# A fused transformer tower in fp32: moving set-up work between the engines ahead of the first attention group

## The edit

The root of `s2_bc` moves ahead of `queries(0, 0)` on ScalarE, and both halves of its reciprocal move ahead on VectorE. The copy of the transposed parameters goes from ScalarE to VectorE; the copies of `e_c` come later. ScalarE and VectorE write both halves of the last token unit, and GpSimd's four copies and the semaphore `last_copy` go; ScalarE does that unit in two parts with `queries(1, 0)` between them. TensorE gets one more and three more warm-up matmuls, and `both_patches(1)` runs ahead of `state_and_rows(0)`.

```diff
@@ -337,12 +337,6 @@
             nc.gpsimd.memset(bo2[:, :], 0.0).then_inc(fills, 1)
             nc.gpsimd.memset(gate[:, :, :], 0.0).then_inc(fills, 1)
             pool.wait_ge(fills, 6)
-            for j in range(2):
-                pool.wait_ge((t_act, t_dve)[j], NU)
-                for c in range(2):
-                    nc.gpsimd.tensor_copy(unit_rows(PAIRS - 1, 1, j, c, 1 - c), unit_rows(PAIRS - 1, 1, j, c, c)).then_inc(
-                        last_copy, 1)
-                    pool.wait_ge(last_copy, 2 * j + c + 1)
             add_states(1)
             pool.wait_ge(s2_done, 1)
             pool.wait_ge(w2_loaded, 16)
@@ -404,16 +398,16 @@
                 act.dma_start(dst[:, :, :], a.partition_broadcast(128)).then_inc(bc_loaded, 16)
             act.dma_start(br_sb[:, :], br.partition_broadcast(128)).then_inc(bc_loaded, 16)
 
-            def tokens(u):
+            def tokens(u, blocks=(0, 1)):
                 p, half = UNIT_PAIRS[u // 2], u % 2
                 act.wait_ge(tok_mm, 2 * u + 1)
-                for c in range(2):
-
-                    for dst in (c,) if u == NU - 1 else range(2):
+                for c in blocks:
+                    for dst in range(2):
                         last = nc.scalar.activation(unit_rows(p, half, 0, c, dst),
                                                     bank[unit_bank(u)][ROWS[c], 0:GT].rearrange("p (n v) -> p n v", n=4),
                                                     ACT.Copy)
-                last.then_inc(t_act, 1)
+                if blocks[-1] == 1:
+                    last.then_inc(t_act, 1)
 
             def queries(m, xx):
                 a = 2 * m + xx
@@ -476,28 +470,29 @@
             tokens(0)
             tokens(1)
             tokens(2)
+            act.wait_ge(bc_loaded, 48)
+            act.wait_ge(fills, 2)
+            nc.scalar.activation(s2_bc[:, :, :], s2_bc[:, :, :], ACT.Sqrt, bias=eps_bn[:, :]).then_inc(s2_sqrt, 1)
             queries(0, 0)
             tokens(3)
             queries(0, 1)
             for j in range(2):
                 act.wait_ge(both_mm, j + 1)
                 nc.scalar.activation(m_sb[:, j, :], bank[BOTH_BANK + j][:, 0:GT], ACT.Copy).then_inc(both_done, 1)
-            act.wait_ge(par_mm, 1)
-            nc.scalar.activation(par[:, :, :].rearrange("p n e -> p (n e)"), bank[par_bank][:, 0:NPAR * EP],
-                                 ACT.Copy).then_inc(par_done, 1)
             act.wait_ge(par_done, 1)
             act.wait_ge(fills, 2)
             for n in range(2):
                 last = nc.scalar.activation(bn_tmp[:, n, :], par[:, 5 * n + 4, :], ACT.Sqrt, bias=eps_bn[:, :])
             last.then_inc(bn_sqrt, 1)
-            act.wait_ge(bc_loaded, 48)
-            nc.scalar.activation(s2_bc[:, :, :], s2_bc[:, :, :], ACT.Sqrt, bias=eps_bn[:, :]).then_inc(s2_sqrt, 1)
             tokens(4)
-            tokens(5)
+
+            tokens(NU - 1, (0,))
 
             for m in range(NG):
                 if m + 1 < NG:
                     queries(m + 1, 0)
+                    if m == 0:
+                        tokens(NU - 1, (1,))
                 else:
                     act.wait_ge(bn_step, 7)
                     hidden1(0)
@@ -725,16 +720,16 @@
                 nc.vector.reciprocal(s2_bc[:, at, :], s2_bc[:, at, :]).then_inc(s2_rec, 1)
 
             odd_differences(0)
+            reciprocal_roots(0)
             tokens(3)
             odd_differences(1)
+            dve.wait_ge(par_mm, 1)
+            nc.vector.tensor_copy(par[:, :, :].rearrange("p n e -> p (n e)"),
+                                  bank[par_bank][:, 0:NPAR * EP]).then_inc(par_done, 1)
             even_differences()
             states(0)
             token_rows(1)
-            dve.wait_ge(e_mm, 1)
-            for var in range(2):
-                last = nc.vector.tensor_copy(e_c[:, var, :, :].rearrange("p h d -> p (h d)"), bank[q_bank[var]][:, 0:GT])
-            last.then_inc(e_done, 1)
-            reciprocal_roots(0)
+            reciprocal_roots(1)
             add_shared(0)
             add_shared(1)
 
@@ -753,9 +748,12 @@
             nc.vector.tensor_copy(swp[0:64, :, :], scb[64:128, :, 0, :])
             nc.vector.tensor_copy(swp[64:128, :, :], scb[0:64, :, 0, :]).then_inc(bn_step, 1)
             nc.vector.tensor_scalar(nb2[:, :], scb[:, 1, 1, :], -1.0, None, ALU.mult).then_inc(bn_step, 1)
+            dve.wait_ge(e_mm, 1)
+            for var in range(2):
+                last = nc.vector.tensor_copy(e_c[:, var, :, :].rearrange("p h d -> p (h d)"), bank[q_bank[var]][:, 0:GT])
+            last.then_inc(e_done, 1)
             tokens(4)
             mask_scores(0, 0)
-            reciprocal_roots(1)
             tokens(5)
 
             def output_weights():
@@ -938,7 +936,7 @@
                     mm(bank[unit_bank(1)][:, 0:columns], warm[:, 0:128], warm[:, 0:columns])
 
             pe.wait_ge(warm_zeroed, 1)
-            keep_clock(3, 256)
+            keep_clock(4, 256)
             pe.wait_ge(wg_loaded, 16)
             for i in range(2):
                 for k in range(4):
@@ -1027,8 +1025,6 @@
                 else:
                     pe.wait_ge(t_act, 2 * UNIT_PAIRS.index(p) + 2)
                     pe.wait_ge(t_dve, 2 * UNIT_PAIRS.index(p) + 2)
-                if p == PAIRS - 1:
-                    pe.wait_ge(last_copy, 4)
 
             def queries(m, xx):
                 c, p = m // PAIRS, m % PAIRS
@@ -1206,7 +1202,7 @@
                         last = mm(bank[at[q]][ROWS[j], 0:FT // 2], bo2[ROWS[q], :], gate_t[ROWS[q], hf, :])
                 last.then_inc(wbo_mm, 1)
 
-            keep_clock(1, 256)
+            keep_clock(4, 256)
             pe.wait_ge(a_act, 2)
             pe.wait_ge(a_dve, 2)
             tokens(0)
@@ -1223,9 +1219,8 @@
             pe.wait_ge(t_dve, 3)
             both_patches(0)
             queries(0, 1)
-
+            both_patches(1)
             state_and_rows(0)
-            both_patches(1)
             pe.wait_ge(par_loaded, 16 * NPAR)
             pe.wait_ge(q_done, 4)
             nc.tensor.transpose(bank[par_bank][:, 0:NPAR * EP], par_rows[:, :],
```

More of the change, by code:

```diff
@@ L160, in build @@
         tok_mm, t_act, t_dve = sem("tok_mm"), sem("t_act"), sem("t_dve")
-        a_sum_done, both_mm, both_done, even_mm, t_add, t_copy, last_copy, odd_dif, even_dif = [
-            sem(n) for n in ("a_sum_done", "both_mm", "both_done", "even_mm", "t_add", "t_copy", "last_copy", "odd_dif",
+        a_sum_done, both_mm, both_done, even_mm, t_add, t_copy, odd_dif, even_dif = [
+            sem(n) for n in ("a_sum_done", "both_mm", "both_done", "even_mm", "t_add", "t_copy", "odd_dif",
                              "even_dif")]
```

## The program it belongs to

```python
# x: (8, 64, 128, 64)  patches of 16 time steps, stride 8 (the end padded by its edge)
x_emb = concat(rfft(patches).real, rfft(patches).imag) @ W.T      # (8, 1024, 64)
h = x_emb
# attention, 8 heads, lower-triangular mask
Omega = einsum('bhtj,buj->bhtu', einsum('bti,hij->bhtj', h, Q), h) * tril
h = layernorm(h + einsum('bhtu,bhui->bti', Omega, einsum('hij,buj->bhui', E, h)))
# feed-forward, 8 experts, gate from the mean over the batch
w = softmax(mean(h, 0) @ Wr + br)
a = relu(bn1(einsum('bfd,edh->bfeh', h, W1) + b1))                # bn: g*(a-m)*rsqrt(v+1e-3)+be
a = relu(bn2(einsum('bfeh,ehk->bfek', a, W2) + b2))
y = einsum('bfed,fe->bfd', einsum('bfeh,ehd->bfed', a, Wo) + bo, w)
out = layernorm(h + y)
```

## Where the time went without the edit

| what | value |
|---|---|
| time, median of 3 runs | 314.79 us (314.77 to 315.98) |
| the profiled execution, its own time | 314.77 us |
| its span in the profile | 312.9 us |
| TensorE busy | 305.0 us (97%) |
| VectorE, ScalarE, GpSimd busy | 220.0, 158.7, 62.7 us |
| the last DMA wait in the chain that ended last | x_sb, to 40.14 us |
| square root of s2_bc on ScalarE, 0.71 us | starts at 44.71 us |
| first w_t copies, last of two ends | 68.76 us |
| next matmuls that read g_sb | start at 68.81 us |

### Profiler output for the unedited kernel

The page is one execution under the profiler, slowest core; times in us unless marked ns, Lnnn a source line. Parts: engine busy times, 40 slices in busy tenths (PEclk is TensorE's granted clock), DMA queues, the critical chain, the costliest instruction groups (busy, mean ns, idle before and its releaser), DMA issues.

```text
span 312.9 us, 12217 instructions
## 1 busy us (share of the span) xinstructions
PE 305.0 (97%) x5337; PEld 239.7 (77%) x5337; DVE 220.0 (70%) x371; ACT 158.7 (51%) x294; POOL 62.7 (20%) x139
## 2 busy tenths in 40 slices
PE   6999999999999999999999999999999999999993
PEld 4899977888889988889888998896554656677752
DVE  3254599667866667866678676756798878877884
ACT  3144350355545356454453935655648657655831
POOL 0000005167323223322132212200410101110100
PEclk9999999999999999999999999999999999999999
DMA  7999993010000000000000005100000060110012
GB/s 271 380 370 409 399 416 119 4 36 2 5 2 2 2 4 2 3 5 2 2 2 4 2 3 114 30 2 2 0 2 2 4 187 19 35 36 13 24 34 67
DMA packets 8039, 23.62 MB, mean 75 GB/s; under 512 B 1668, under 2 KB 4268, under 8 KB 6964
## 3 DMA queue, kind: packets, MB, share of 16 engines
q1 hardware_dynamic: 6948, 21.72, 19.5%
q10 hardware_dynamic: 1040, 1.14, 1.1%
HBM read 20.73 MB, written 2.13 MB: 73 GB/s over the span
## 4 chain that ended last, share of the span: by engine, by line
PE 90%; DMA 7%; DVE 1%; issue 1%; ACT 0%; SPq 0%; ACTq 0%
PE bank L933 89%; DMA x_sb<-in_x 6%; DMA wg<-in_L_tok_W 1%; DVE a_w L579 1%; SPq L253 0%; DVE o_ln L925 0%; ACT h L461 0%; PE bank L1465 0%; DVE o_ln L873 0%; DVE y_sb L907 0%; ACT sqf L565 0%; DVE rstd L922 0%; ACT ex L466 0%; DVE var L917 0%; DVE rstd L868 0%
## 5 line engine op out<-in xcount | busy, mean ns | idle before, releaser
L438 ACT ACTIVATE w_t<-bank 128x512 f32<-128x512 f32 x63 | 34.2, 594 | 41.1 <-PE bank L933 41.1
L842 DVE SCALAR_TENSOR_TENSOR h2w<-bank,nb,w_bc 128x512 f32<-128x512 f32 x64 | 44.8, 745 | 7.4 <-PE bank L933 6.8
L933 PE MATMUL bank<-x_sb,a_w 64*64 64x256 f32 (+1 forms) x832 | 46.2, 371 | 0.8 <-DVE a_w L579 0.8
L639 DVE TENSOR_TENSOR o_sb<-bank,dup 128x512 f32<-128x512 f32 x64 | 41.1, 684 | 5.3 <-PE bank L933 5.0
L933 PEld LDWEIGHTS bank<-x_sb,a_w 64*64 64x64 f32 x832 | 38.0, 133 | 7.7 <-ACT a_w L391 1.2
L933 PE MATMUL bank<-h,w_s 64*64 64x512 f32 x256 | 38.4, 595 | 0.3 <-ACT h L461 0.3
L310 POOL TENSOR_TENSOR g_sb<-g_sb,st_sb 128x64 f32<-128x64 f32 x60 | 19.3, 322 | 91.6 <-DVE st_sb L611 31.3
L933 PE MATMUL bank<-x_t,w_s 64*64 64x512 f32 x256 | 37.6, 591 | 0.0
L461 ACT ACTIVATE h<-bank,scb 128x512 f32<-128x512 f32 x32 | 24.9, 777 | 25.1 <-PE bank L933 24.9
L933 PE MATMUL bank<-s_t,q_w 64*64 64x256 f32 x512 | 37.4, 381 | 0.0
L933 PE MATMUL bank<-q_sb,s_t 64*64 64x256 f32 x512 | 35.6, 377 | 0.0
(11 more groups left out here) (133 smaller groups left out, 428.1 us busy)
## 6 DMA issues: line engine op xcount, KB each, us to landing
x_sb<-in_x SPq DMA_DIRECT2D x8, 1152.0 KB, 10.1
x_sb<-in_x SPq DMA_DIRECT2D x8, 896.0 KB, 13.6
w_bc<-w_dram SPq DMA_DIRECT2D x4, 512.0 KB, 6.9
result<-o_ln SPq DMA_DIRECT2D x7, 256.0 KB, 2.2
wg<-in_L_tok_W SPq DMA_DIRECT2D x1, 306.0 KB
e_nat<-in_L_attn_E ACTq DMA_DIRECT2D x2, 128.0 KB, 12.6
g_bc<-in_L_ffn_g ACTq DMA_DIRECT2D x1, 256.0 KB, 15.6
s_bc<-in_L_ffn_v ACTq DMA_DIRECT2D x1, 256.0 KB, 18.1
```

The lines of the kernel that those rows point to most:

```text
L438: nc.scalar.activation(dst, bank[w_bank[j]][:, :].rearrange("p (k h t) -> p k h t", k=2, h=HP), ACT.Copy).then_inc(w_done, 1)
L639: nc.vector.tensor_tensor(o_sb[:, hh % 2, h2, :].rearrange("p (a t) -> p a t", t=CH), bank[p_bank[h2]][:, :].rearrange("p (a t) -> p a t", ...
L842: nc.vector.scalar_tensor_tensor(h2w[:, n % 2, j, ep, :], bank[z2_bank(s, j)][:, :], nb2[:, ep:ep + 1], w_bc[:, ep, cols], ALU.max, ALU.mu ...
L933: return nc.tensor.matmul(o, lhs_t, rhs, start=start, stop=stop, skip_group_check=True)
```

## On the chip

Slower: a run takes 0.91% more time than it did.

The changed kernel took 318.66 us (median of 9 runs, 317.71 to 319.55) and the kernel before, on the same chip, 315.98 us (314.50 to 317.35). The ratio is 1.0091, with a 95% interval of 1.0069 to 1.0112. Of the three runs of before that stood in the table ahead of the prediction the median was 314.79 us; with more runs it lay 1.2 us higher.

The account below looks back on a forecast made before the run. The x transfers set the pace until 40.1 us, gapless TensorE from 42.4 us. 314.8 + 3.6 (early root) + 0.6 (doubled copies) = 319.0 us; predicted 318.6 us, range 314.6 to 320.4.

Parts of the forecast that it names:

- The term for the early root: ScalarE's root waits for br_sb until 36.9 us, then table load, root and VectorE's reciprocal; odd patches about 3.6 us later.
- is absorbed while the x transfers are still landing: Early on TensorE: the four added 256-column warm-up matmuls cost nothing, as x transfers set the pace until 40.1 us.
- the other moves: Moved matmuls and later query copies fit inside the 3.6 us wait; VectorE's parameter copy and e_c come where TensorE needs none yet.
- The doubled copies of the last token unit: ScalarE's doubled tokens(5) copies add 1.25 us ahead of the first w_t copy, after 0.60 us idle: about 0.6 us more.
- The way to the other side: Broadcasts land by about 31 us, root and reciprocal fall into idle time, time is 314.3 us; chance of faster 0.07.

## Afterwards

### Why the prediction was right, and where its steps were off

**The time and the direction held.** Forecast were 318.6 us and a slower kernel; measured were 318.66 us and a ratio of 1.0091 (1.0069 to 1.0112). The closeness is partly luck: the sum was 4.2 us on top of 314.79 us, the measured difference is 2.7 us by the medians, on top of a kernel before that measured 315.98 us over nine runs. The term for the early root came out at less than half its size, and costs that the forecast had put at nothing came in beside it.

**The main cause is the one forecast: ScalarE's early square root waits for a load that lands late.** The change puts the root of `s2_bc` ahead of the first query copies, and the root waits for three broadcast loads, of which the last, br_sb (4 KB), isn't its input at all. With the root and its reciprocal put back, and everything else of the change kept, the kernel took 316.08 us, 1.0010 times before (0.9989 to 1.0030), in place of 1.0091. Moving only the root and half its reciprocal ahead in the kernel before made that one 1.0056 times as long (1.0035 to 1.0076). And with br_sb taken out of the root's wait the changed kernel, with its former warm-ups of three and one, went from 1.0069 to 1.0024 times before. The trace of the changed kernel with the former warm-ups shows the chain: br_sb landed at 36.3 us, the root ended at 37.1 us and the reciprocal at 38.8 us, and then VectorE did its copies of the fourth unit of tokens (`tokens(3)`) and, until 43.8 us, the differences of x that the odd patches need. The odd patches began on TensorE at 43.96 us in place of 42.34 us. TensorE hardly has a gap to make that good later: in the kernel before it was busy without a pause from 50 to 200 us.

**What stays open is how the loss is shared in the changed kernel as it stands.** Its one profiled execution (318.57 us) shows no wait of the root for br_sb, but a late start of TensorE. With the root put back, the profiled execution had the faster start: its first token matmuls began at 8.56 us and not at 10.78 us, its odd patches at 43.25 us and not at 45.45 us. So this pair of traces differs by the start and not by the root. None of the ten runs with the root put back was above 316.33 us, and none of the nine of the changed kernel was below 317.71 us; that a late start was rarer in the one set than in the other is not excluded.

**The size of the root's term was off: 1.6 us, not 3.6 us.** The forecast put the table load (1.28 us) behind the landing of br_sb. It runs ahead of the wait: with the former warm-ups it began at 30.67 us and the root at 36.33 us. In the kernel before, nothing kept ScalarE waiting at that place, so its trace could not show this. Another 0.6 us is br_sb itself, which landed at 36.3 us and not at 36.9 us. The Trainium skill, in "ScalarE: Activation LUTs", section "What ACT_TABLE_LOAD costs", gives about 1283 ns for one load; every trace here agrees with 1.28 us.

**The step that failed: what the four added warm-up matmuls cost "is absorbed while the x transfers are still landing".** In the kernel before TensorE waited only 0.27 us for the x transfer that lands at 40.1 us, and 0.82 us ahead of its first token matmuls, so there was about 1 us to absorb. And the transfers are no fixed clock: SyncE issues the later ones only when TensorE has used up the x that they overwrite. The chain of the kernel before that ended last shows it (start, length, what):

```profile
7.43 14.13 PE bank L933 x235
...
21.57 0.33 SPq L253
...
22.89 17.24 DMA x_sb<-in_x
40.14 0.14 issue
40.27 1.96 PE bank L933 x32
```

In the profiled execution of the changed kernel the eight warm-up matmuls put the first token matmuls at 10.78 us in place of 7.43 us, and the odd patches 3.1 us late, with br_sb landed in time. Over many runs the warm-ups count for less. Alone in the kernel before, four and four of them made it 1.0021 times as long (0.9995 to 1.0046), with seven runs at 314.8 to 315.8 us and three near 317.7 us; three and four made it 1.0031 times as long (1.0003 to 1.0058), with seven of ten runs at 316.8 to 317.6 us. In the changed kernel, taking them back gave a ratio of 1.0069 (1.0044 to 1.0094) in place of 1.0091 (1.0069 to 1.0112); the two intervals overlap, so what they add to the root's wait is not clear of noise. The traces show why the two need not add up. In the two profiles with the first token matmuls at 10.78 us br_sb landed at 33.3 and 34.0 us, ahead of the place of the root; in the six with them between 7.19 and 8.56 us it landed at 36.3 to 37.2 us, and an early root has to wait. Either delay alone brings the odd patches 1.6 to 3.1 us late, which fits that no run of the changed kernel was under 317.71 us.

**That the other moves cost nothing was slightly off.** With br_sb out of the root's wait, the odd patches still began at 42.90 us, 0.6 us late: the matmuls of `both_patches(1)` wait for the last x transfer, and `state_and_rows(0)`, which filled that wait before, now comes behind it (TensorE's wait for x was 0.85 us in that kernel, 0.27 us before). The copies of `e_c`, now ahead of the copies of the fifth unit of tokens on VectorE, cost TensorE another 0.16 us.

**The doubled copies of the last token unit were right in place and a little large in size.** They delay ScalarE's first `w_t` copies, which TensorE's next matmuls (those that read g_sb) wait for. Forecast were 0.6 us; TensorE waited 0.37 us for them in all four profiles that have the two-part copy of the last token unit.

**The way to the other side did not come true.** A faster kernel, at 314.3 us, asked for the broadcasts to land by about 31 us. In the changed kernel br_sb landed at 33.3 us, in time for the root, but in an execution in which TensorE had been held up by more (3.1 us) than the root's wait cost elsewhere (1.6 us).

### What to carry to other kernels

Before work is moved ahead, look up in the trace when the last load under its wait lands, not when the work itself last ran: a wait that cost nothing at 44.7 us cost ScalarE 4.4 us when it came at 32 us, in the changed kernel with its former warm-ups. Give a load that the work doesn't read a semaphore of its own. And where one profile points at a part of a change, undo that part alone before believing it: here the one profiled execution blamed the warm-ups, while putting the root back took the time from 1.0091 to 1.0010 times before.

### What the runs showed of the hardware that was not expected

**The moment at which TensorE's matmuls become fast differs between executions.** The warm-up matmuls ahead of the first token matmuls, all of one form, took 431 ns a record (two records make one matmul) in the profile of before and 654 ns in that of after; a burst of four took 1.99 us or 3.78 us. The groups of instructions by form, 5.8 to 11 us; the first fence is the kernel before, the second the changed one, the third the kernel before with four matmuls in the second burst:

```profile
L933 PE MATMUL bank<-warm 128*128 128x256 f32 x2 | 0.7, 431 | 0.0
```

```profile
L931 PE MATMUL bank<-warm 128*128 128x256 f32 x8 | 3.8, 654 | 0.0
```

```profile
L933 PE MATMUL bank<-warm 128*128 128x256 f32 x8 | 2.0, 392 | 0.0
```

The factor of 1.9 between the bursts (3.78 / 1.99) is near that between 2.4 and 1.2 GHz. The granted clock doesn't tell the two apart, as it reads 1.00, the level of 2.4 GHz, in both kernels. Two stretches of the changed kernel (us, TensorE busy and instructions, granted clock, DMA share, GB/s):

```profile
5.00:8.00 3.00, 3.00 (x35) 1.00 1.03 427
8.00:11.00 3.00, 3.00 (x11) 1.00 0.99 410
```

In the changed kernel TensorE was busy without a gap from 1.45 us and its matmuls were fast only from 10.8 us on; in the kernel before, with gaps, they were fast from 5.9 us on. And with the root put back, which leaves TensorE's work up to there as in the changed kernel, and just as free of gaps, the second burst of four began at 6.64 us and took 1.99 us. The Trainium skill, in "TensorE: Matmul & The Clock Gate", section "What's actually happening", says that the number of slow matmuls at the start varies from run to run of one kernel. The 1.99 and 3.78 us of the same burst behind the same work agree with that. More warm-ups bought nothing here (1.0021 and 1.0031 times before), and in two of the four profiles with a burst of four ahead of the tokens they were the work that ran slowly.

**A load of 4 KB took up to 23 us.** br_sb, the last of ScalarE's loads, was under way for 23.2 us in the kernel before and for 18.7 us in the profiled execution of the changed one. There SyncE had waited 32.4 us in all for TensorE before it could issue its later x transfers, against 29.4 us before; that this is why br_sb landed sooner is argued, not shown. The Trainium skill, in "DMA: Bandwidth & Descriptors", section "Issuing engines are not separate DMA queues", says that transfers issued from different engines interleave on the same 16 DMA engines. The traces agree: the 16 engines were busy 0.93 to 0.97 of the first 40 us, and in the kernel before br_sb, issued by ScalarE, landed at 36.9 us while an x transfer of SyncE was under way (22.89 to 40.13 us).
